# A new prologue, five buffers of gathered rows and a last expert in two halves, in a transformer block with routed experts on one core

## The diff under test

**Prologue.** The load of the first 512 tokens moves from SP's queue to ACT's, ahead of everything there. PE gets 23 matmuls that nothing reads, on a tile of zeros (`keep_busy`): 8 ahead of the transpose of c, 11 behind the products with wmod, 4 behind the first transposes. The first normalisation moves from POOL's two instructions to four on DVE. On DVE c_t, the moments and ca and sa come ahead of the seven small operations for the head masks. The first k copy moves from ACT to DVE. `mod_rows` is split: the copies out of PSUM stay ahead of unit 0's first mask, the arithmetic (`gates`) goes behind it, and DVE's wait for `s_bc` in unit 1 goes from the unit's start to the first instruction that reads the rows.

**Index.** Count, token number and index of expert 0's first column become instructions of their own, and the first gather waits for that index alone.

**Expert stage.** Five row buffers instead of four, three result buffers instead of two. POOL's order: gathers 0 to 4, then scatters with a pair of gathers (half an expert) behind each of the first six. The last expert is computed in two halves of 256 tokens (`PIECES`). Results are released column by column, and each scatter waits for its own column. From expert 5 on, the next piece's transposes come behind the output matmuls instead of ahead of them (`LATE`).

The normalisation (xn) now stands behind ca, sa and the head masks in DVE's queue. The diff, cut to its core:

```diff
+    NXG = 5
+    NOB = 3
+    PIECES = [(e, 0, CT) for e in range(NE - 1)] + [(NE - 1, 0, 2), (NE - 1, 2, CT)]
+    LATE = NXG + 1
...
-            eng.dma_start(xall[:, 0:UT, :], xv[:, 0:UT, :]).then_inc(s_x, 16)
             eng.dma_start(wmod_sb, wmod).then_inc(s_mod[10], 16)
...
             rstd1_of(0, 0)
-            normalise1(0, 0)
             rstd1_of(1, 1)
...
-            def gather(e):
-
-                eng.wait_ge(s_idx, e + 1)
-                if e >= 4:
-                    eng.wait_ge(s_o, e - 3)
-                for j in range(CT):
+            def gather(e, j0=0, j1=CT):
+
+                if j0 == 0 and e >= NXG:
+                    eng.wait_ge(s_o, CT * (e - NXG + 1))
+                for j in range(j0, j1):
+                    if e == 0 and j == 0:
+                        eng.wait_ge(s_idx0, 1)
+                    elif j == j0:
+                        eng.wait_ge(s_idx, e + 1)
+                    eng.indirect_dma_start(out=xg[e % NXG][:, j, :], out_offset=None, in_=rows[:, :],
...
-                       .then_inc(s_xg[e % 4], 16)
+                       .then_inc(s_xh[j // 2] if e == NE - 1 else s_xg[e % NXG], 16)
...
             def scatter(e):
 
-                eng.wait_ge(s_o, e + 1)
                 if e:
                     eng.wait_ge(s_sc, 16 * CT * e)
                 for j in range(CT):
+                    eng.wait_ge(s_o, CT * e + j + 1)
                     eng.indirect_dma_start(out=out[:, :],
...
-                                           in_=o_sb[e % 2][:, j, :], in_offset=None, compute_op=ALU.add)\
+                                           in_=o_sb[e % NOB][:, j, :], in_offset=None, compute_op=ALU.add)\
                        .then_inc(s_sc, 16)
...
-            for e in range(3):
+            gather(0, 0, 1)
+            gather(0, 1, CT)
+            for e in range(1, NXG):
                 gather(e)
-            for e in range(NE):
-                if e + 3 < NE:
-                    gather(e + 3)
-                scatter(e)
+            scatter(0)
+            gather(5, 0, 2)
+            scatter(1)
+            gather(5, 2, 4)
+            scatter(2)
+            gather(6, 0, 2)
+            scatter(3)
+            gather(6, 2, 4)
+            scatter(4)
+            gather(7, 0, 2)
+            scatter(5)
+            gather(7, 2, 4)
+            scatter(6)
+            scatter(7)
...
         @block.scalar
         def _(eng):
+            eng.dma_start(xall[:, 0:UT, :], x.rearrange("(t p) d -> p t d", p=P)[:, 0:UT, :]).then_inc(s_x, 16)
             eng.wait_ge(s_c, 16)
...
             modulate1(0)
             q_copy(0, 0, 0)
-            k_copy(0, 0)
             eng.wait_ge(s_vinit, 1)
             v_copies(0, 0)
...
+            nc.vector.memset(begun[:, 0, :], 0.0).then_inc(s_fill, 1)
             eng.wait_ge(s_mod[0], 1)
...
+            eng.wait_ge(s_mod[4], 1)
+            nc.vector.tensor_copy(c_t[:, :], ps[:, 0, 0:NB]).then_inc(s_mod[5], 1)
+            eng.wait_ge(s_x, 16)
+            moments1(0, 0)
+            eng.wait_ge(s_mod[6], 1)
+            nc.vector.tensor_scalar(ca_t[:, :], ps[:, 0, NB:2 * NB], 1.0, None, ALU.add)
+            nc.vector.tensor_copy(sa_t[:, :], ps[:, 0, 2 * NB:3 * NB]).then_inc(s_mod[11], 1)
             eng.wait_ge(s_hi, 1)
             nc.vector.tensor_scalar(head_odd[:, :], head_i[:, :], FD, None, ALU.bitwise_and).then_inc(s_hm, 1)
...
-            eng.wait_ge(s_mod[4], 1)
-            nc.vector.tensor_copy(c_t[:, :], ps[:, 0, 0:NB]).then_inc(s_mod[5], 1)
-            eng.wait_ge(s_x, 16)
-            moments1(0, 0)
+            eng.wait_ge(s_rs1, 1)
+            for t in range(UT):
+                k = nc.vector.tensor_scalar(xn1[:, t, :], xall[:, t, :], mom1[0][:, t, 0:1], rstd1[0][:, t:t + 1],
+                                            ALU.subtract, ALU.mult)
+            k.then_inc(s_xn1, 1)
             eng.wait_ge(s_const, 1)
             nc.vector.tensor_copy(mask[BK:P, :, :], mask[0:BK, :, :])
-            eng.wait_ge(s_mod[6], 1)
-            nc.vector.tensor_scalar(ca_t[:, :], ps[:, 0, NB:2 * NB], 1.0, None, ALU.add)
-            nc.vector.tensor_copy(sa_t[:, :], ps[:, 0, 2 * NB:3 * NB]).then_inc(s_mod[11], 1)
             eng.wait_ge(s_vz, 1)
...
             eng.wait_ge(s_hm, 6)
+            eng.wait_ge(s_kp, 1)
+            for h in range(2):
+                k = nc.vector.tensor_scalar(k_bd[0][0][:, :, h, :], ps[:, B_FR, :].rearrange("p (b k) -> p b k", k=BK),
+                                            head_m[:, h:h + 1], None, ALU.mult)
+            k.then_inc(s_k[0], 1)
 
             def mod_rows():
...
+
+            def gates():
+
                 eng.wait_ge(s_mod[7], 1)
                 g = mod_sb[:, 2:6:3, :]
                 nc.vector.tensor_scalar(g_sign[:, :, :], g, 0.0, 2.0, ALU.is_ge, ALU.mult)
...
                 if isinstance(u, int) and u == 1:
-                    eng.wait_ge(s_bc, 48)
                     eng.wait_ge(s_wb, 48)
...
                 if first:
                     mod_rows()
                 mask_first(u, 0, 0)
+                if first:
+                    gates()
                 if not first:
                     y_out(4 * v + 3, 1, 1)
+                    if isinstance(u, int) and u == 1:
+                        eng.wait_ge(s_bc, 48)
                     gate(v, 0)
...
-            count_inside(0)
+                k.then_inc(s_in0 if j1 == 1 else s_in, 1)
+
+            count_inside(0, 0, 1)
+            eng.wait_ge(s_in0, 1)
+            nc.vector.scalar_tensor_tensor(tok_i[:, 0, 0:1], ps[:, SLOT_BANK[0], P - 1:P], float(P), inside[:, 0, 0:1],
+                                           ALU.mult, ALU.add).then_inc(s_tok0, 1)
+            count_inside(0, 1, CT)
+            eng.wait_ge(s_tok0, 1)
+            nc.vector.tensor_scalar(idx[:, 0, 0:1], tok_i[:, 0, 0:1], NTOK - 1, None, ALU.bitwise_and).then_inc(s_idx0, 1)
...
+            for n, (e, j0, j1) in enumerate(PIECES):
+                if n + 1 < LATE:
+                    x_copy(n + 1)
+                if e >= NOB:
+                    eng.wait_ge(s_sc, 16 * CT * (e - NOB + 1))
+                g = xg[e % NXG]
+                for j in range(j0, j1):
+                    c = CT * e + j
+                    eng.wait_ge(s_op, c + 1)
+                    if e:
+                        eng.wait_ge(s_o, c - CT + 1)
...
+                    nc.vector.tensor_tensor(o_b[:, j, :], ps[:, 4 + j % 2, j * P:(j + 1) * P], b2_sb[:, e, :], ALU.add)\
+                        .then_inc(s_ob, 1)
+                    eng.wait_ge(s_ob, c + 1)
+                    nc.vector.scalar_tensor_tensor(o_sb[e % NOB][:, j, :], o_b[:, j, :],
+                                                   g[:, j, 2 * D + e:2 * D + e + 1], g[:, j, D:2 * D],
+                                                   ALU.mult, ALU.mult).then_inc(s_o, 1)
+                if LATE <= n + 1 < len(PIECES):
+                    x_copy(n + 1)
...
+            def keep_busy(n):
+
+                for i in range(n):
+                    mm(ps[:, B_PV, :], begun[:, 0, 0:P], begun[:, 0, :], start=True, stop=True)
+
+            eng.wait_ge(s_fill, 1)
+            keep_busy(8)
             eng.wait_ge(s_const, 1)
             eng.wait_ge(s_mod[3], 1)
             tr(ps[:, 0, 0:NB], c_silu[:, :], ident[0:NB, 0:NB]).then_inc(s_mod[4], 1)
...
             eng.wait_ge(s_mod[10], 16)
             mm(ps[:, 0, NB:2 * NB], wmod_sb[:, D:2 * D], c_t[:, :], start=True, stop=True)
             mm(ps[:, 0, 2 * NB:3 * NB], wmod_sb[:, 0:D], c_t[:, :], start=True, stop=True).then_inc(s_mod[6], 1)
+            keep_busy(11)
             eng.wait_ge(s_wa, 32)
             to_h_t(0)
+            keep_busy(4)
             project_q(0, 0)
             project_k(0, 0)
             project_v(0)
...
+                if n + 1 < LATE:
+                    to_x_t(n + 1)
...
+                for j in range(j0, j1):
+                    if CT * e + j >= 2:
+                        eng.wait_ge(s_ob, CT * e + j - 1)
                     for k in range(FC):
-                        last = mm(ps[:, 4 + e % 2, j * P:(j + 1) * P], g_sb[:, k, j * P:(j + 1) * P], w2_sb[:, e, k, :],
+                        last = mm(ps[:, 4 + j % 2, j * P:(j + 1) * P], g_sb[:, k, j * P:(j + 1) * P], w2_sb[:, e, k, :],
                                   start=(k == 0), stop=(k == FC - 1))
-                last.then_inc(s_op, 1)
+                    last.then_inc(s_op, 1)
+                if LATE <= n + 1 < len(PIECES):
+                    to_x_t(n + 1)
```

101 lines of the change are left out of this document (45 added, 56 removed).

## The computation

```
x: 16 sequences of 256 tokens, 128 wide (4096 tokens)
sa, ca, ga, sb, cb, gb = six rows of 128 per sequence, from silu(c) @ wmod
h = layernorm(x) * (1 + ca) + sa
x = x + ga * attention(h)              # 16 heads, second-order feature map, causal
h = layernorm(x) * (1 + cb) + sb
p = softmax(h @ Ws + bs)               # 8 experts
for each expert e:                     # takes the 512 tokens with the largest p[:, e]
    rows = h[tokens]                   # gather
    o = gelu(rows @ W1[e] + b1[e]) @ W2[e] + b2[e]
    final[tokens] += o * p[tokens, e]  # scatter-add
out = x + gb * final
```

## The kernel as it stood

| what | us |
|---|---|
| median of three runs | 350.55 (350.15 to 350.63) |
| profiled execution, its own time | 347.35 |
| span of the profiled execution, first to last instruction | 345.6 |
| PE busy | 245.1 (71%) |
| DVE busy | 210.2 (61%) |
| POOL busy | 177.3 (51%) |
| ACT busy | 162.8 (47%) |

### Its profile

One profiled execution on the slowest core, in us unless ns is written; L12 is line 12 of the kernel. 1 busy time (PEld: TensorE's weight loads), 2 busy tenths in 40 slices (PEclk: granted clock), 3 DMA queues, 4 the chain that ended last, 5 costly groups with the idle time before them and its releaser, 6 DMA issues.

```text
span 345.6 us, 8069 instructions
## 1 busy us (share of the span) xinstructions
PE 245.1 (71%) x3056; PEld 173.1 (50%) x3056; DVE 210.2 (61%) x675; ACT 162.8 (47%) x223; POOL 177.3 (51%) x221
## 2 busy tenths in 40 slices
PE   1679999999999999999873341140899986769300
PEld 1346666767676676767652240030377754636300
DVE  5162898989999898987986668869232222122200
ACT  6265869685885968688530166400433333033000
POOL 5517437274663727451524200006767887876666
PEclk9998999999999999999985565555699999898855
DMA  6707101010110101010010799982333344333233
GB/s 192 206 3 293 78 17 48 17 33 17 33 32 15 46 15 30 18 47 18 17 48 16 95 91 100 339 168 70 108 82 55 56 78 59 52 77 31 23 30 30
DMA packets 30542, 24.06 MB, mean 70 GB/s; under 512 B 6368, under 2 KB 27184, under 8 KB 30128
## 3 DMA queue, kind: packets, MB, share of 16 engines
q0 software_dynamic: 6848, 9.06, 18.8%
q1 hardware_dynamic: 23664, 14.59, 14.1%
HBM read 15.11 MB, written 8.54 MB: 68 GB/s over the span
## 4 chain that ended last, share of the span: by engine, by line
DVE 33%; PE 22%; POOL 19%; issue 13%; ACT 8%; DMA 3%; DVEq 1%; POOLq 0%; ACTq 0%
POOL out_y L570 10%; PE ps L1347 5%; PE ps L1357 4%; POOL rstd L481 3%; ACT area L703 3%; DVE y_s L785 3%; DMA out_y<-o_sb,idx 3%; PE ps L1145 3%; DVE low L1058 3%; DVE y_n L790 2%; DVE wgt L760 2%; DVE xn L825 2%; DVE area L750 2%; POOL area L560 2%; PE ps L1175 2%
## 5 line engine op out<-in xcount | busy, mean ns | idle before, releaser
L634 ACT ACTIVATE wgt<-ps 128x1024 f32<-128x1024 f32 x64 | 62.3, 1027 | 37.2 <-PE ps L1145 37.2
L570 POOL DMA_INDIRECT out_y<-o_sb,idx x32 | 50.5, 1578 | 17.7 <-issue 8.5
L560 POOL DMA_INDIRECT area<-token_rows,idx x32 | 31.0, 969 | 52.1 <-DVE idx L1071 42.7
L1145 PEld LDWEIGHTS ps<-area 32*128 32x128 f32 x1024 | 42.1, 184 | 25.4 <-ACT wgt L644 13.2
L1145 PE MATMUL ps<-area 32*128 32x64 f32 (+3 forms) x1024 | 50.3, 321 | 3.3 <-ACT wgt L634 1.2
L1175 PE MATMUL ps<-wgt,v_bd 128*32 128x259 f32 (+3 forms) x1024 | 43.6, 312 | 2.9 <-DVE y_t L776 2.1
L714 ACT ACTIVATE area<-ps,b_sb 128x512 f32<-128x512 f32 x32 | 21.9, 687 | 49.6 <-PE ps L1347 49.6
L1175 PEld LDWEIGHTS ps<-wgt,v_bd 128*32 128x32 f32 x1024 | 29.9, 112 | 14.4 <-DVE y_t L776 3.3
L1357 PE MATMUL ps<-modb,area 128*128 128x128 f32 x256 | 33.1, 292 | 2.1 <-ACT area L714 2.1
L1357 PEld LDWEIGHTS ps<-modb,area 128*128 128x128 f32 x256 | 32.0, 207 | 3.9 <-ACT area L714 3.9
L1347 PE MATMUL ps<-area,xall 128*128 128x512 f32 x64 | 31.0, 629 | 1.0 <-DVE area L1077 1.0
(11 more groups left out here) (181 smaller groups left out, 442.1 us busy)
## 6 DMA issues: line engine op xcount, KB each, us to landing
modb<-mod_rows SPq DMA_DIRECT2D x3, 1024.0 KB, 7.5
out_y<-x SPq DMA_DIRECT2D x16, 128.0 KB, 1.8
token_rows<-h SPq DMA_DIRECT2D x16, 128.0 KB, 1.9
token_rows<-gb_mod POOLq DMA_DIRECT2D x1, 2048.0 KB, 28.2
xall<-in_w SPq DMA_DIRECT2D x1, 2048.0 KB, 29.2
modb<-in_w SPq DMA_DIRECT2D x8, 256.0 KB, 6.4
xall<-in_x SPq DMA_DIRECT2D x2, 768.0 KB, 8.7
xall<-in_x SPq DMA_DIRECT2D x2, 256.0 KB, 5.1
```

The lines of the kernel that those rows point to most:

```text
L560: eng.indirect_dma_start(out=xg[e % 4][:, j, :], out_offset=None, in_=rows[:, :], in_offset=bass.IndirectOffsetOnAxis(ap=idx[:, e, j:j + 1 ...
L570: eng.indirect_dma_start(out=out[:, :], out_offset=bass.IndirectOffsetOnAxis(ap=idx[:, e, j:j + 1].bitcast(u32), axis=0), in_=o_sb[e % 2][ ...
L634: k = nc.scalar.activation(wgt[bb][:, 2 * half:2 * half + 2, :, 0:256], ps[:, 2 * half:2 * half + 2, :].rearrange("p c (a q) -> p c a q", ...
L1145: return mm(ps[:, cc, col:col + SEQ - key * BK], k_bd[par][qd][r, 4 * bb + key, :, :].rearrange("p a k -> p (a k)"), q_sb[par][qd][r, t0 + ...
```

## Measured

Faster: a run takes 2.8% less time than it did.

The kernel after the change takes 341.0 us (median of 4 runs, 340.63 to 341.15); the kernel before took 350.5 in the same comparison. The ratio is 0.9721, with a 95% interval of 0.9705 to 0.9737: 9.8 us less by the ratio and 9.5 by the medians, against 10.05 forecast. The profiled execution has a span of 339.2 us, from its first to its last instruction, and took 341.0 itself.

The account below looks back on a forecast made before the run. Limits change by stage, with POOL's issuing bounding the expert stage and a chain through all engines the prologue. Gains 5.75 + 2.2 + 0.7 + 1.4 = 10.05 take the median 350.55 to 340.5 us, range 338.5 to 343.8.

Parts of the forecast that it names:

- The expert stage, 5.75: Expert stage: POOL's new order of gathers and scatters removes parts of three pauses and ends the span at 339.85, gaining 5.75.
- Expert 0's result is there at about 256 already: Expert stage: the first scatter, now at 260.03, finds its result ready, so extra gathers cover the old pause of 1.59.
- What hides: Expert stage: a gather pair covers each landing with 0.3 left; the last half expert has 11 us, a whole one needed 7.5.
- The prediction's last sentence: Expert stage: the prediction is wrong there if PE's rows come so late that POOL waits for results.
- The prologue, 2.2 + 0.7 + 1.4 = 4.3: Prologue and unit 0: 2.2 at the first square, 0.7 from the gates' arithmetic, 1.4 from the clock at the weighted sum.
- The gates' 0.7: Unit 0: gates' arithmetic leaves the way of the first mask, for which PE waits 0.72 at 26.06; 0.7 gained.
- The slow stretch, 1.4: Unit 0: the weighted sum and transposes behind it run at full clock with PE closer packed; gain 1.4, bounds 0 and 1.7.
- C: Prologue: the eleven matmuls run at half clock and are in the way, losing 2.6 of the gain: 343.1, chance 0.16.
- B: Unit 0: the slow stretch stays, since PE still waits for ACT's squares in front of it: 341.9, chance 0.22.
- E: Prologue: its gain does not arrive because unit 1 waits for transfers that start no earlier: 344.8, chance 0.06.
- D: Expert stage: gathers behind a scatter delay its landing by a microsecond, 4.2 over six rounds: 344.7, chance 0.07.
- F: Expert stage: 24 new semaphore waits ahead of POOL's scatters; at 0.45 each all 10.05 is gone, at 0.6 354.9; chance 0.04.

Follow-up runs that it names:

- the second run of before: The kernel before the change, unedited, profiled a second time: this execution took 350.52 us, where its first profiled execution took 347.35.
- the other execution of after: The kernel after the change, unedited, run again beside other kernels on one chip: 342.14 us, ratio 0.9751 to the kernel before.

## Looking back

### Why the prediction was right, point by point

**What bounds the stage: right.** POOL issues from end to end and compute has slack, except at the first two experts.

**The baseline: incomplete.** The step from the profiled 347.35 to the median, 3.2 higher, was the right arithmetic, but the 3.2 us had a place: the late result that the first profile lacked. I should have asked where it stood, since it was in the very stage that I was costing.

**The expert stage, 5.75: the step that failed is "Expert 0's result is there at about 256 already".** The extra gathers were to cover the old pause, 1.29 of the sum. In ordinary executions the old pause is 4.95, and the new order has 3.66 + 1.53, so that nothing is gained there. What is gained is the landings: 2.49 + 2.57 + 2.50 against 2.17, which is 5.39, less two gaps of 0.30, 4.8. That, from pauses that I had put at 4.43, is nearly all of the stage: measured alone 4.9 (4.1 to 5.7), and from the first gather to the end the second run of before has 348.8 - 234.83 = 114.0, after 109.3. The run with undivided gathers pays 3.5 of it back. The forecast of 105 was 4.3 too low because it was summed from an execution without the late result.

**What hides: right, but the work took longer than I said.** These are rows of after, of the first and the second half of expert 7:

```profile
314.01 1.99 PE L1409 MATMUL ps<-area,xall 128*128 128x256 f32 x8 [0.89 <-DVE area L1125]
...
323.34 3.78 PE L1409 MATMUL ps<-area,xall 128*128 128x256 f32 x8 [0.52 <-DVE area L1125]
...
330.18 0.35 DVE L1143 SCALAR_TENSOR_TENSOR o_sb<-area 128x128 f32<-128x128 f32 x1
```

The second half's rows are used from 322.14 and the third column of the expert is asked for at 333.71, 11.6 us later, where I had 11. But half an expert took 8.0 from the first transpose to that column's scaling (322.14 to 330.18), more than the 7.5 that I read for a whole one: its first layer took 3.78 at a granted clock of 0.50, where the first half's took 1.99 at 1.00. The column is ready at 330.53, so 3.2 us are left over. The run in one piece shows the price without the cover. The column instructions cost nothing that a row shows. The prediction's last sentence named this way to be wrong: POOL does wait for results, but early, not late.

**The index: right,** nothing that one run can show.

**The prologue, 2.2 + 0.7 + 1.4 = 4.3: the sum right (4.4 alone, 3.7 to 5.2), its parts not.** At the first square 3.2 us are gained where I had 2.2 for everything, and 2.9 of them come from the fillers. I had ca and sa at 7.73 as before; wmod landed earlier, so they came at 6.62, and the eleven ended at 8.96 instead of 10.3. (My 2.2 also left out the 0.14 by which the k copy is dearer on VectorE.) The gates' 0.7 is borne out roughly: from the first square to the first weighted sum 7.26 before, 6.23 without fillers, 6.74 after. **The slow stretch, 1.4, was sized far too large.** From the first weighted sum to that of the second unit (46.02 before, 45.87 in its second run, 42.12 after) it is 19.96 in the execution of before that has the stretch, 19.39 in the one that hasn't, and 19.78 after: 0.6 for the stretch, and 0.2 that arrives. Three executions without the added matmuls lack it, so they aren't needed to remove it. The first gather is 4.94 earlier all the same. Of this, 3.8 are there at the last unit's weighted sum (165.95 before, 162.13 after); 1.1 more come between it and the first gather, where the sum had no term, and what brings them stays open.

**The clock.** Before, the four transposes took 1.08 and q 2.08; after, 0.63 and 1.12, behind fillers that went from 0.43 to 0.23 each. The Trainium skill (TensorE: Matmul & The Clock Gate, Part 1) was cited for a slow default that activity lifts and for a moment that differs from run to run; both agree with these rows, 2.53 or 4.20 to 4.66 for the same eleven matmuls.

**The rivals.** C is no alternative but a share of the executions: three of ten profiles, at a price of 1.55 at the first gather, not 2.6. B and E fall with the weighted sum at 22.34 (1.31) and the first gather at 229.92. D falls: the gap ahead of the scatters behind a pair stays 0.30 (0.41 once, with sixteen gathers in a row). F falls with the 0.30 ahead of the new waits where no result is late; its thresholds were a little off, since 10.05 over 24 waits is 0.42, not 0.45. So 340.5 came within 0.5 us because the expert stage gave 4.7 where 5.75 was summed and the prologue 4.9 where 4.3 was, 1.1 of it without a term: the directions and the main waits were right, the closeness was luck. In the other execution of after the first gather is at 231.47, and the prologue gave 3.4.

**What stays open** is the mechanism of the late result. It goes with long rows of gathers, lasts 2 to 5 us beyond them, and is not a matter of the handshake, of the place of the first scatter or of either half of the change. That the rows of gathers bring it, and not something else that goes on in the same stretch, is not shown, and the first profile of before has sixteen in a row without it. Whether the matmuls themselves or only their signals are late the rows of a timeline can't say, since a matmul's end is modelled. The Trainium skill (Perfetto Trace Analysis, Per-engine timelines) says as much: TensorE's end is computed from the size of the instruction, and the signal goes out only when PSUM has acknowledged the write. That agrees with columns recorded by 249.3 and taken up at 258.38. The trace also holds the time of each signal, and it speaks for late signals: with outputs handed over whole, the four columns of expert 0 are recorded as done at 246.62, 247.52, 248.41 and 249.31, some 0.9 apart, and their signals at 253.93, 258.17, 258.26 and 258.35, the last three 0.09 apart, much closer than the columns were computed.

### What to carry to other kernels

Before summing from one profile, ask where the difference between its own time and the median of the timed runs stands: here it was a wait in the stage to be changed. Scatters that must follow each other's landing want other work of at least the landing's length between them (two gathers cover it), but that work should not be piled up in one long row ahead of the first result: twelve, fourteen or sixteen gathers did a little better here than twenty. A few matmuls that nothing reads, ahead of a serial prologue, were worth as much as all moves of work between engines in it (1.9 to 2.9 us against some 2.0).

### What the runs showed that I had not expected

In a long row of indirect gathers (1.25 us each) the results of TensorE reach VectorE and ScalarE 2.6 to 12 us after their matmuls are recorded, in all twelve profiles with fourteen to twenty gathers ahead of the first scatter, the first one of before excepted. The same profiles hold fewer records of DMA signals than were sent: 64 gathers and scatters make 1024, the first profile of before has all of them, the second 773, after 675. The missing ones lie above all in the row of gathers: between 230 and 255 after issues gathers with 304 signals and has 76 records, where the first profile of before has 225 for 256. Whether recording itself has a part in it can't be told, since every run listed here was recorded; an execution that is not might lack the late result. The Trainium skill (NOTIFIC — the notification-queue block, 7.1 Overflow) says that the block which records events can hold an engine back when it fills; no run here shows that it did.

In the prologue TensorE's rate has risen before the eleven added matmuls in seven executions and only at their end in three, and some 1.5 us at the first gather hang on it. The column of the granted clock reads 1.00 for both, so the durations (0.23 or 0.42 for 512 columns) had to tell.
